# A Mamba tower on one core: the end of softplus moves from VectorE to GpSimd, and a third of u*dt to the next step

**Trace summary.** One profiled execution on the slowest core, in us unless ns is written; L12 is line 12 of the kernel. 1 busy time (PEld: TensorE's weight loads), 2 busy tenths in 40 slices (PEclk: granted clock), 3 DMA queues, 4 the chain that ended last, 5 costly groups with the idle time before them and its releaser, 6 DMA issues.

```text
span 12518.3 us, 203961 instructions
## 1 busy us (share of the span) xinstructions
PE 11159.7 (89%) x64280; PEld 6787.2 (54%) x64368; DVE 10317.2 (82%) x8503; ACT 9744.7 (78%) x20557; POOL 9743.9 (78%) x4933
## 2 busy tenths in 40 slices
PE   4999999999999999999999999999999999977777
PEld 2555555555555555555555555555555555542222
DVE  6888888888888888888888888888888888877777
ACT  5878878887887887887887887888887888856666
POOL 5888888888888888888888888888888888851110
PEclk7999999999999999999999999999999999988898
DMA  2111111111111111111111111111111111110000
GB/s 62 52 47 56 56 44 58 56 46 55 55 48 52 59 44 56 56 48 53 58 45 53 59 45 55 55 48 53 58 48 53 56 48 52 55 33 15 12 16 14
DMA packets 591682, 605.88 MB, mean 48 GB/s; under 512 B 47729, under 2 KB 580898, under 8 KB 590242
## 3 DMA queue, kind: packets, MB, share of 16 engines
q1 hardware_dynamic: 587554, 585.62, 14.6%
q0 software_dynamic: 3072, 6.30, 0.2%
HBM read 568.73 MB, written 10.49 MB: 46 GB/s over the span
## 4 chain that ended last, share of the span: by engine, by line
POOL 39%; issue 23%; PE 22%; DVE 13%; ACT 2%; POOLq 1%; DVEq 0%; DMA 0%; ACTq 0%; SPq 0%
POOL state L600 31%; DVE state L1138 5%; PE b_bank L1468 5%; PE y_bank L1481 4%; POOL exp_t L625 3%; POOL xn_rs L591 2%; PE b_bank L1665 2%; POOL dt_w L614 2%; PE y_bank L1646 2%; PE c_bank L1513 2%; DVE u_buf L1101 2%; POOL gated L607 1%; PE k_bank L1421 1%; PE f_bank L1413 1%; DVE u_buf L1109 1%
## 5 line engine op out<-in xcount | busy, mean ns | idle before, releaser
L600 POOL TENSOR_TENSOR state<-state,c_bc 128x1024 f32<-128x1024 f32 x3072 | 7639.3, 2490 | 1405.9 <-DVE state L1138 1389.1
L1138 DVE TENSOR_TENSOR_SCAN state<-decay,b_bank 128x1024 f32<-128x1024 f32 x3072 | 6992.9, 2280 | 1703.1 <-PE b_bank L1468 1652.2
L834 ACT ACTIVATE decay<-dt_w,ea 128x508 f32<-128x508 f32 x6144 | 4025.9, 708 | 228.0 <-DVE state L1138 192.8
L1468 PE MATMUL b_bank<-d_b,dtu_t 64*128 64x256 f32 x24576 | 3555.2, 408 | 388.7 <-DVE state L1138 158.9
L1481 PEld LDWEIGHTS y_bank<-ident,state 128*128 128x128 f32 x24576 | 2838.4, 143 | 1257.7 <-issue 1118.8
L1481 PE MATMUL y_bank<-ident,state 128*128 128x128 f32 x24576 | 3314.1, 279 | 8.9 <-POOL state L600 7.8
L1468 PEld LDWEIGHTS b_bank<-d_b,dtu_t 64*128 64x128 f32 x24576 | 2160.4, 190 | 1090.5 <-issue 671.8
L847 ACT ACTIVATE d_b<-id,bt 128x64 f32<-128x64 f32 x8192 | 2055.4, 335 | 0.0
L1413 PE MATMUL f_bank<-xn_rs,win 96*128 96x512 f32 x1536 | 897.4, 713 | 142.2 <-POOL xn_rs L591 138.5
L1347 DVE TENSOR_TENSOR d_b<-d_b,b_bank 128x512 f32<-128x512 f32 x1024 | 667.5, 685 | 269.0 <-PE b_bank L1665 210.0
L775 ACT ACTIVATE exp_t<-u_buf 128x512 f32<-128x512 f32 x384 | 239.4, 624 | 637.4 <-DVE u_buf L1101 637.4
(11 more groups left out here) (222 smaller groups left out, 11393.5 us busy)
## 6 DMA issues: line engine op xcount, KB each, us to landing
c_bc<-c_scratch SPq DMA_DIRECT2D x1024, 512.0 KB, 3.7
win<-in_w_in_dram SPq DMA_DIRECT2D x16, 576.8 KB, 4.3
c_scratch<-bct SPq DMA_DIRECT2D x512, 8.0 KB, 1.5
wbk<-in_w_back_dram SPq DMA_DIRECT2D x16, 288.0 KB, 4.2
xn_rs<-dt_w SPq DMA_DIRECT2D x32, 128.0 KB, 2.3
xn_rs<-state SPq DMA_DIRECT2D x32, 128.0 KB, 2.3
xn_rs<-win SPq DMA_DIRECT2D x32, 128.0 KB, 2.3
h_scratch<-c_bc SPq DMA_DIRECT2D x4, 768.0 KB, 3.4
```

What stands on the lines that cost most here:

```text
L600: pool.tensor_tensor(s_j, s_j, c_bc[:, QN * q:QN * q + QN, 2 * S * pr:2 * S * (pr + 1)].rearrange("p n (b t) -> p b n t", b=2), ALU.mult). ...
L834: act.activation(decay[:, grp % 3, :, n, 1:S], nd[:, :, 1:S], ACT.Exp, scale=ea[:, a:a + 1]).then_inc(decay_full, 1)
L1138: dve.tensor_tensor_scan(state[:, j % RS, :, :, :].rearrange("p a n t -> p (a n t)"), decay[:, j // 2 % 3, 2 * pr:2 * pr + 2, :, :].rearra ...
L1468: ins = pe.matmul(out_v, dtu_t[rows, i, 2 * pr + h, :], d_b[rows, pr, h, QN * q:QN * q + QN, :], start=True, stop=True)
```

**Old kernel.**

| what | value |
|---|---|
| median of 3 runs | 12531.76 us |
| profiled execution | 12520.12 us, span 12518.3 us |
| PE busy | 11159.7 us (89%) |
| DVE busy | 10317.2 us (82%) |
| ACT busy | 9744.7 us (78%) |
| POOL busy | 9743.9 us (78%) |
| chain that ended last | POOL 39%, issue 23%, PE 22%, DVE 13% |
| times_c, L600 | 3072 of 2490 ns |
| scan, L1138 | 3072 of 2280 ns |
| subtraction of softplus on GpSimd, L614 | 384 of 1429 ns |
| u*dt on GpSimd, L625 | 768 halves of 803 ns |

**Reference program.**

```python
h = rmsnorm(x, nw)
u, z = jnp.split(jnp.einsum('blh,ch->blc', h, in_w), 2, axis=-1)
u = jax.nn.silu(causal_conv(u, cw, cb))
proj = jnp.einsum('bli,ci->blc', u, xp_w)
dt_r, Bm, Cm = (proj[..., :R], proj[..., R:R + N], proj[..., R + N:])
dt = jax.nn.softplus(jnp.einsum('blr,ir->bli', dt_r, dtw) + dtb)
A = -jnp.exp(a_log)
# selective_scan, for each token:
dA = jnp.exp(dt_t[:, :, None] * A)
h = dA * h + (dt_t * u_t)[:, :, None] * B_t[:, None, :]
y = jnp.einsum('bin,bn->bi', h, C_t)
# then y + u * Dp, y * silu(z), x + y @ ow
```

**Modification.** Before, VectorE made a correction e = (w - 1) - exp, GpSimd subtracted it from log w in three thirds, and VectorE then took -relu minus each third. After, VectorE does one operation on all 1536 columns, e' = -relu + e, in slot 16, and GpSimd ends each third as e' - log w. GpSimd's list becomes: softplus thirds in slots 16, 17 and 22, u*dt of two thirds in 18 and 19, `scale_x` in 20, and u*dt of the last third in slot 0 of the next step. The transposes of u*dt move from slots 21, 22, 23 to 20, 22 and slot 1 of the next step, and ScalarE's copies of them from 22, 23, 0 to 21, 23, 2. The last transpose uses `c_bank` instead of `k_bank`.

```diff
-        TURN_BANKS = (k_bank, f_bank, k_bank)
+        TURN_BANKS = (k_bank, f_bank, c_bank)
...
-            def add_ln(fi, m):
-
+            def take_ndt(fi, m):
                 if m == 0:
                     pool.wait_ge(ln1_ready, fi.count(1, 1))
-                pool.tensor_tensor(w_t[:, m, :], w_t[:, m, :], exp_t[:, m, :], ALU.subtract).then_inc(q_ready, 1)
+                    pool.wait_ge(pre_ready, fi.count(1, 1))
+                need(pool, decay_full, fi.count(2 * SLOTS, 2 * PER_IB * (m + 1) - 2 * SLOTS))
+                pool.tensor_tensor(ndt[:, m, :], exp_t[:, m, :], w_t[:, m, :], ALU.subtract).then_inc(ndt_ready, 1)
...
-                    if front and j in (16, 17, 18):
-                        add_ln(f, j - 16)
-                    if front and j in (19, 20, 21):
-                        take_dtu(f, j - 19)
-                    if norm and j == 22:
+                    if j == 0 and not first:
+                        take_dtu(g, 2)
+                    if front and j in (16, 17, 22):
+                        take_ndt(f, (16, 17, 22).index(j))
+                    if front and j in (18, 19):
+                        take_dtu(f, j - 18)
+                    if norm and j == 20:
                         scale_x(h)
...
-                    if j == 0:
+                    if j == 2:
                         keep_dtu(g, 2)
...
-                    if front and j in (22, 23):
-                        keep_dtu(f, j - 22)
+                    if front and j in (21, 23):
+                        keep_dtu(f, (j - 21) // 2)
...
-            def take_ndt(fi, m):
-                dve.wait_ge(q_ready, fi.count(IB, m + 1))
-                dve.wait_ge(rel_ready, fi.count(IB, m + 1))
-                need(dve, decay_full, fi.count(2 * SLOTS, 2 * PER_IB * (m + 1) - 2 * SLOTS))
-                dve.scalar_tensor_tensor(out=ndt[:, m, :], in0=rel_t[:, m, :], scalar=-1.0, in1=w_t[:, m, :],
-                                         op0=ALU.mult, op1=ALU.subtract).then_inc(ndt_ready, 1)
+            def less_relu(fi):
+
+                dve.wait_ge(less_ready, fi.count(1, 1))
+                dve.wait_ge(rel_ready, fi.count(IB, IB))
+                dve.scalar_tensor_tensor(out=exp_t[:, :, :], in0=rel_t[:, :, :], scalar=-1.0, in1=exp_t[:, :, :],
+                                         op0=ALU.mult, op1=ALU.add).then_inc(pre_ready, 1)
...
-                        if j in (18, 19, 20):
-                            take_ndt(f, j - 18)
+                        if j == 16:
+                            less_relu(f)
...
+                    if j == 1 and not first:
+                        turn_dtu(g, 2)
                     if j == 3 and not first:
                         y_back(b, 2)
...
-                    if front and j >= 21:
-                        turn_dtu(f, j - 21, norm)
+                    if front and j in (20, 22):
+                        turn_dtu(f, (j - 20) // 2, norm)
```

More of the change, by code:

```diff
@@ L215, in lm_tower @@
         ln1_ready = sem("ln1_ready")
-        q_ready = sem("q_ready")
+        pre_ready = sem("pre_ready")
         ndt_ready = sem("ndt_ready")
@@ L643, in _ @@
             for m in range(IB):
-                add_ln(Step(0, 0), m)
+                take_ndt(Step(0, 0), m)
             for m in range(IB):
@@ L1211, in _ @@
             less(p)
-            for m in range(IB):
-                take_ndt(p, m)
+            less_relu(p)
             steps_loop(dve, step)
@@ L1400, in in_proj @@
                 elif m == 1:
-                    need(pe, dtut_ready, fi.count(IB, 0))
+                    need(pe, dtut_ready, fi.count(IB, 1 - IB))
                     pe.wait_ge(ln_ready, fi.count(1, 1))
                 elif m == 2:
+                    need(pe, dtut_ready, fi.count(IB, 0))
                     need(pe, g_ready, fi.count(IB, 3 - 2 * IB))
@@ L1449, in turn_dtu @@
                 if m == 2:
-                    pe.wait_ge(dtut_ready, fi.count(IB, 1))
+                    need(pe, g_ready, fi.count(IB, 2 - IB))
                 for c in range(2 * SEQP):
@@ L1485, in sum_states, with y_back @@
                 ins.then_inc(turned, 1)
-            def y_back(g, i, first=False, front=True):
+            def y_back(g, i, first=False, front=True, last=False):
                 pe.wait_ge(y_kept, g.count(IB, i + 1))
@@ L1500, in y_back @@
                     pe.wait_ge(g_ready, g.count(IB, 2))
+                    if not last:
+                        pe.wait_ge(dtut_ready, g.plus(1).count(IB, IB))
                 for t in range(TILES):
@@ L1571, in _ @@
                 sum_states(last, j)
-            y_back(last, 2)
+            y_back(last, 2, last=True)
             out_proj(last, 0, front=False)
```

**Outcome.** Run time stayed within half a per cent, up by 0.46%.

| | before | after |
|---|---|---|
| median | 12532.76 us (5 runs) | 12591.7 us (5 runs, 12573.44 to 12603.45) |
| ratio, 95% interval | 1 | 1.0046, 1.0035 to 1.0057 |
| profiled execution | 12520.12 us, span 12518.3 us | 12588.73 us, span 12586.9 us |
| a step over the loop's jump, mean | 86.04 us | 87.28 us |
| a step inside the loop's body, mean | 84.27 us | 84.11 us |

The change made the kernel 0.46% slower; the forecast was 12455 us, 0.6% faster. The hardware loop holds two steps, so every second step's end has the jump in it.

The account below looks back on a forecast made before the run. TensorE, then GpSimd from slot 16 into the next step, set the time; 0.2 us sure plus a third of 1.2 us give 0.6 us a step, 77 us over 128 steps: 12455 us. Range: 1.6 us saved to 0.2 us lost a step.

Parts of the forecast that it names:

- TensorE's wait for scale_x goes, and one for the last third of u*dt comes in its place, 0.2 us a step gained in all 128 steps: At the step's end, TensorE's 2.02 us wait goes and one in slot 1 replaces it; some 0.2 us a step sure.
- GpSimd does the same work up to there: Up to the end of u*dt, 1.41 us of GpSimd's u*dt move behind times_c of slot 0 and none go.
- The 1.2 us wait of TensorE for a scan goes in part: Slot 2's scan starts up to 2 us earlier, removing about a third of TensorE's 1.2 us wait a step.
- The wide VectorE operation costs GpSimd 1.4 us, as the three short ones did: The 1536-column operation stretches the multiplication beside it from 2.36 to 3.77 us, equal to the three short ones' cost.
- the way to a slower kernel that was named: Ahead of slot 17's scan, stretch plus late scan cost GpSimd 0.5 us a step: 12596 us; slower by over 0.2%: 0.19.

**Why the prediction was wrong.**

**The main cause.** The change puts GpSimd's scaling of the normed x two slots earlier, ahead of the multiplication of slot 21. TensorE's sums of those states are its last work before the step ends, and they now stand 2.5 us for them. In every second step the hardware loop jumps right behind these sums, and TensorE has 3 us without work, which cannot begin before. With the scaling alone put back to slot 22 the kernel took 12388.54 us, ratio 0.9897 to the kernel before, against 1.0046 for the whole change: its place costs 1.49%, 187 us. All the rest of the change together gains 1.0%. This gain the place of the scaling eats. Over the jump the sums of slot 21 start, on average, 23.8 us after slot 16's multiplication in the kernel before, 20.7 us with the scaling put back, and 23.0 us with the whole change; TensorE is back from the jump after 27.8, 25.9 and 27.9 us, counted the same way. So the changed kernel is no later at the jump than the kernel before, but it has gained nothing either, and behind the jump it has the transposes of the last third of u*dt and more low clock: the granted clock in the steps over the jump was 0.97 before, 0.96 with the scaling put back and 0.93 with the change. With the scaling one slot later than the change has it, just behind the multiplication of slot 21, the steps over the jump fell from 87.28 to 84.82 us; but those inside the body rose from 84.11 to 85.51 us, since TensorE's whole wait, 5.0 us, then fell just ahead of the last transposes, with the low clock behind it, and the kernel took 12532.55 us, ratio 1.0012.

**"TensorE's wait for scale_x goes, and one for the last third of u*dt comes in its place, 0.2 us a step gained in all 128 steps": the step that failed.** The sum went by when the scaling was done and left out what it was moved in front of. GpSimd's list is in order; a 2.36 us operation two places earlier makes two multiplications 2.36 us later, and TensorE waited for one of them, 2.47 us in every step. It also took the one end of a step that it had rows for as every end. That one had no jump in it. Over the jump there was no wait for scale_x to take away (in the kernel before TensorE stood for it in 59 of 59 steps inside the body and in 1 of 60 over the jump), and in 59 of 60 none for u*dt came in its place: in the step that was looked at u*dt ended 4.5 us before TensorE came to transpose it. There TensorE's path sets the end, and not GpSimd's, of which the sum was made. Inside the loop's body the change cost nothing on average (84.27 to 84.11 us a step); over the jump it cost 1.24 us.

**TensorE's clock was no term of the sum.** Behind the two new stands eight sums took 1.97 and 1.88 us for 1.04, and a product 1.77 and 1.92 us for 1.14; the granted clock over the layers' middle fell from 0.97 to 0.95. The stand that went had its price too, 1.91 us for the sums and 1.48 us for the product behind it. With needless transposes in both new stands the clock was 0.98 and the kernel took 12508.72 us, ratio 0.9992: the clock that this gives back is worth 0.54%, about 68 us, in part in both kinds of step (84.11 to 83.29 and 87.28 to 86.62 us). That alone undoes the loss; but it leaves the step over the jump 2.1 us longer than putting the scaling back does, at the same granted clock. It is the second cause and hangs on the first in part, since one of the two stands is the one that the scaling made. The levels agree with the Trainium skill, page "TensorE: Matmul & The Clock Gate", section "What's actually happening", which gives the array two clocks, 1.2 GHz when it has been idle and 2.4 GHz when busy: 1.88 us against 1.04 is close to that factor of two.

**"GpSimd does the same work up to there": right.** From slot 16's multiplication to the end of the last u*dt it took 6115.37 - 6082.91 = 32.46 us, where the same work before took 6084.78 - 6052.30 = 32.48 us. Where TensorE kept its clock, the in_proj of slot 2 did come sooner inside the body: with the needless transposes in both stands 35.07 us after slot 16's multiplication, on average, where it was 35.56 us before and 35.68 us with the change. The forecast had a gain of 0.2 us.

**"The 1.2 us wait of TensorE for a scan goes in part": right in size.** It fell from 105.2/87 = 1.2 to 64.0/86 = 0.7 us a step, and the stretch from slot 2 to slot 16 from 48.72 to 48.36 us on average; a third of 1.2 us was forecast.

**"The wide VectorE operation costs GpSimd 1.4 us, as the three short ones did": right, and so the way to a slower kernel that was named was the wrong one.** Its row, and the multiplication beside it, after:

```profile
6082.74 1.73 DVE L1131 SCALAR_TENSOR_TENSOR exp_t<-rel_t,exp_t 128x1536 f32<-128x1536 f32 x1
...
6082.91 3.79 POOL L600 TENSOR_TENSOR state<-state,c_bc 128x1024 f32<-128x1024 f32 x1 [1.08 <-DVE state L1141]
```

3.79 us against 2.36 is the 1.4 us. Against it, GpSimd's thirds of softplus fell from 1429 to 1268 ns, its halves of u*dt from 803 to 725 ns, and a multiplication that had taken 2.82 us beside one of the short VectorE operations took 2.36 us: some 0.5 us a step each. The new end of softplus alone, on the old schedule, took 12541.98 us, ratio 1.0021: 26 us, a seventh of what the place of the scaling costs. The prediction gave this way 12596 us; that it lies near the measured 12592 us is chance. The Trainium skill, page "SBUF — State Buffer", section "Who interferes with whom", says that a VectorE instruction with two inputs in SBUF contends with a GpSimd one that reads SBUF; the trace agrees, by the 1.4 us.

**What stays open.** Why the new end of softplus alone costs 0.2% when its parts balance: in the kernel before TensorE kept its full clock through seven of 59 steps over the jump, 83.2 to 83.6 us each, and with the new end alone through none, and what decides that was not followed. And how far the stand in slot 1 could be turned into time: with the transposes one slot later it went, yet the kernel took 12553.88 us, ratio 1.0043. A VectorE operation of at most 0.83 us then took over 4 us in 51 of 128 steps, and the next in_proj stood for VectorE.

**What to carry to other kernels.**

When an operation moves forward in an engine's list, price what it passes: each operation that it overtakes comes later by its whole length, and the question is which of them another engine waits for. Look at every kind of boundary of an unrolled loop, above all the one with the jump: a wait read in one of them need not be in the other. See what each engine's last work before the jump waits for; here 2.3 us earlier at the sums ahead of the jump were 2.0 us earlier behind it. And count a stand of TensorE twice, a new one and one that goes: the stand, and the work behind it, which may run at half the clock. What that second part costs hangs on whether another wait follows soon that hides it.

**What the runs showed of the hardware.**

- At the loop's jump TensorE was without work for 2.9 us on average in the kernel before, 3.2 us in the changed one, and 4.1 us with the scaling put back, where it arrived 2.9 us earlier than in the changed one. The work behind it mostly ran at the low clock: a product 2.08 us for 1.14, an in_proj 3.78 us for 1.98. The Trainium skill, page "Advanced Engine Details and Errata", section "Control Flow Timing", gives a compare-and-branch about 108 ns. The gap here is some thirty times that, so that one such instruction does not account for it; what it consists of was not taken apart.
- More work on TensorE made the kernel faster: 14 transposes of the identity in every second step gave 0.23%, and with 18 more in every step 0.54%.
- A VectorE operation with two SBUF inputs, at most 0.83 us in the changed kernel, took 5.71 us beside a GpSimd that went from one operation to the next without a gap.
- What a stretch of low clock costs depends on where it falls. Of the changed kernel's steps inside the body about half took 83.25 us and half 84.85 us, with the same work. In the shorter ones the clock was low 3.8 us on average, all of it ahead of TensorE's wait for the last third of u*dt, which hides it; in the longer ones it was low another 3.4 us or more behind that wait.
